# Fifteen lookups instead of twelve, products of two samples at a time

## The edit

Tables 1, 5 and 7 (1,250 rows, ten chunks each) are looked up instead of gathered: 15 lookups, 11 gathered tables, 44 gathers in groups of four, four and three. After each gather GpSimd fills a buffer that nothing reads, and it waits for the previous fill before the next. Ten of the twelve groups are turned beside the lookups, in the banks of `ps_gram`; two follow in the tail, in `ps_z`. `xt` is padded to 32 columns a sample and the samples are reordered, so that one matmul multiplies two samples: 64 rows by 54 columns, of which the two diagonal blocks are used. `gram` is one piece instead of two and stands ahead of the second half of layer 1; VectorE transposes its blocks with four instructions, one for each band of 32 rows. To find room, the weights of layer 2 and the two dense blocks of layer 1's weights are loaded later, into buffers that the lookups leave, and the dense rows are loaded a second time in the new order.

```diff
-ONEHOT_TABLES = [4, 10, 11, 17, 19, 20, 24, 25, 3, 0, 8, 14]
+ONEHOT_TABLES = [4, 10, 11, 0, 17, 19, 1, 20, 24, 5, 25, 3, 7, 8, 14]
 VP = 125
-CHUNKS = [8] * 9 + [10] + [8] * 2
+CHUNKS = [8] * 3 + ([10] + [8] * 2) * 4
...
-UNITS = [[0], [1, 2], [3, 4], [5, 6], [7, 8], [9], [10, 11]]
+UNITS = [[0], [1, 2], [3], [4, 5], [6], [7, 8], [9], [10, 11], [12], [13, 14]]
...
-GROUP_SIZES = [4, 4, 3, 3]
+GROUP_SIZES = [4, 4, 3]
...
-AFTER_LOOKUP = [[], [], [], [0], [1], [2], [3], [4], [5], [6, 7], [8], []]
-IN_GRAM = [9]
+AFTER_LOOKUP = [[], [], [], [0], [1], [2], [3], [4], [5], [], [6], [7], [8], [9], []]
+IN_GRAM = []
 IN_GAP = []
 BEFORE_GRAM = [[], [], []]
-AFTER_LAYER2 = [[10, 11, 12], [13, 14, 15], []]
+AFTER_GRAM = [[10], [], []]
+AFTER_LAYER2 = [[11], [], []]
...
+EARLY_GROUPS = sum(len(groups) for groups in AFTER_LOOKUP)
+POSITIONS = np.arange(B).reshape(B // (2 * NPAD), 2, NPAD // RUN, RUN).transpose(0, 2, 1, 3).ravel()
...
-        xt = sb("xt", [P, B // RUN, N, RUN], F32)
+        xt = sb("xt", [P, B // RUN, NPAD, RUN], F32)
+        xt_rows = xt[:, :, :, :].rearrange("p q n r -> p (q n) r")
...
-        ps_rows = bank("ps_rows", 2)
-        ps_gram = bank("ps_gram", 2)
+        ps_gram = bank("ps_gram", 4)
         ps_z = bank("ps_z")
         ps_h2 = bank("ps_h2")
-        SPB = NPAD // 2
+        SPB = NPAD // 4
+        def rows_bank(g):
+            return ps_gram[:, g % 2, :] if g < EARLY_GROUPS else ps_z[:, 0, :]
...
+        unread = sb("unread", [P, 256], F32)
+        unread_written = sem("unread_written")
...
+            for i, u in enumerate((NU - 3, NU - 2)):
+                sp.wait_ge(onehot_ready, BEFORE_UNIT[u] + COMPARED[u])
+                sp.wait_ge(distance_ready, u + 1)
+                sp.dma_start(w1_dense[i], w1[:, ZC + i, :]).then_inc(w1_dense_landed, 16)
+            sp.wait_ge(part_ready[LOW], 2 * ((NOH - 1) // TABLE_RING * TABLE_RING + 1))
             sp.dma_start(w2_sb[:, :, :], w2).then_inc(layers_landed, 16)
...
                     ).then_inc(group_landed[g], 16)
+                    if paced:
+                        pool.wait_ge(unread_written, paced)
+                    paced += 1
+                    pool.memset(unread[:, :], 0.0).then_inc(unread_written, 1)
...
-            def turn_group(g):
+            def turn_group(g, z_turns=0):
                 t, features = GROUPS[g]
-                if g >= 2:
+                if g >= EARLY_GROUPS:
+                    pe.wait_ge(group_copied, g)
+                    if z_turns:
+                        pe.wait_ge(z_copied, z_turns)
+                elif g >= 2:
                     pe.wait_ge(group_copied, g - 1)
                 if g == 0:
                     pe.wait_ge(ident_landed, 16)
                 pe.wait_ge(group_landed[g], 16 * len(features))
                 for slot, n in enumerate(features):
-                    last = pe.transpose(ps_rows[:, g % 2, slot * P:(slot + 1) * P],
+                    last = pe.transpose(rows_bank(g)[:, slot * P:(slot + 1) * P],
                                         rows_sb[:, t % ROWS_RING, GATHERED.index(n - 1), :], ident)
                 last.then_inc(group_turned, 1)
...
-            def gram(t, half):
-                if half == 0:
-                    pe.wait_ge(group_copied, GROUPS_UP_TO[t])
-                    pe.wait_ge(lookup_copied, PIECES if t else NOH)
-                    if t == 0:
-                        pe.wait_ge(dense_copied, 1)
-                        pe.wait_ge(gram_zeroed, 1)
-                    else:
-                        pe.wait_ge(blocks_turned, t)
-                for s in range(SPB):
-                    for j in range(P // NPAD):
-                        b = t * P + j * NPAD + half * SPB + s
-                        x = xt[:, b // RUN, :, b % RUN]
-                        last = pe.matmul(ps_gram[j * NPAD:j * NPAD + N, half, s * N:(s + 1) * N], x, x,
+            def gram(t):
+                pe.wait_ge(group_copied, max(GROUPS_UP_TO[t], EARLY_GROUPS))
+                pe.wait_ge(lookup_copied, PIECES if t else NOH)
+                if t == 0:
+                    pe.wait_ge(dense_copied, 1)
+                    pe.wait_ge(pads_zeroed, 1)
+                else:
+                    pe.wait_ge(blocks_turned, t)
+                for s in range(NPAD):
+                    for j in range(2):
+                        q = (t * P + 2 * NPAD * j) // RUN + s // RUN * 2
+                        last = pe.matmul(ps_gram[2 * NPAD * j:2 * NPAD * (j + 1), s // SPB, s % SPB * 2 * N:(s % SPB + 1) * 2 * N],
+                                         xt_rows[:, q * NPAD:(q + 2) * NPAD, s % RUN], xt[:, q:q + 2, 0:N, s % RUN],
                                          start=True, stop=True)
-                if half == 1:
-                    last.then_inc(gram_done, 1)
+                last.then_inc(gram_done, 1)
...
-            gram(0, 0)
+            gram(0)
             for g in IN_GRAM:
                 turn_group(g)
-            gram(0, 1)
             lookup(NOH - 1, 1)
             for g in IN_GAP:
                 turn_group(g)
-            turn_z(0, range(ZC))
             for k in range(2):
                 layer1_dense(0, k)
+            turn_z(0, range(ZC))
             for t in range(TILES - 1):
                 layer1_pairs(t, 0)
                 for g in BEFORE_GRAM[t]:
-                    turn_group(g)
-                gram(t + 1, 0)
+                    turn_group(g, t + 1)
+                gram(t + 1)
+                for g in AFTER_GRAM[t]:
+                    turn_group(g, t + 1)
                 layer1_pairs(t, 1)
-                gram(t + 1, 1)
                 for half in range(2):
                     layer2(t, half)
                 for g in AFTER_LAYER2[t]:
-                    turn_group(g)
+                    turn_group(g, t + 1)
                 if t < TILES - 2:
-                    layer1_dense(t + 1, 0)
+                    for k in range(2):
+                        layer1_dense(t + 1, k)
                     turn_z(t + 1, range(ZC))
-                    layer1_dense(t + 1, 1)
             t = TILES - 1
...
-            dve.memset(ps_gram[:, :, 0:SPB * N], 0.0).then_inc(gram_zeroed, 1)
+            dve.memset(xt[:, :, N:, :], 0.0).then_inc(pads_zeroed, 1)
...
-                blocks = ps_gram[:, :, 0:SPB * N].rearrange("p k (s m) -> p m k s", m=N)
-                if t < TILES - 1:
-                    dve.transpose(zz[:, 0:N, :], blocks).then_inc(blocks_turned, 1)
-                    dve.wait_ge(blocks_turned, t + 1)
-                else:
-                    dve.transpose(zz[:, 0:FIRST_ROWS, :], blocks[:, 0:FIRST_ROWS]).then_inc(blocks_turned, 1)
-                    dve.transpose(zz[:, FIRST_ROWS:N, :], blocks[:, FIRST_ROWS:N]).then_inc(blocks_turned, 1)
-                    dve.wait_ge(blocks_turned, t + 2)
+                blocks = ps_gram[:, :, 0:SPB * 2 * N].rearrange("p k (s i m) -> p i m k s", i=2, m=N)
+                for j in range(P // NPAD):
+                    rows = slice(j * NPAD, (j + 1) * NPAD)
+                    last = dve.transpose(zz[rows, 0:N, :], blocks[rows, j % 2])
+                last.then_inc(blocks_turned, 1)
+                dve.wait_ge(blocks_turned, t + 1)
...
```

More of the change, by code:

```diff
@@ L62 @@
 UNIT_RING = 2
+NU = len(UNITS)
 IDROW_RING = 3
@@ L93 @@
 assert sum(GROUP_SIZES) == len(SOURCES)
-AFTER_LOOKUP = [[], [], [], [0], [1], [2], [3], [4], [5], [6, 7], [8], []]
-IN_GRAM = [9]
+AFTER_LOOKUP = [[], [], [], [0], [1], [2], [3], [4], [5], [], [6], [7], [8], [9], []]
+IN_GRAM = []
 IN_GAP = []
 BEFORE_GRAM = [[], [], []]
-AFTER_LAYER2 = [[10, 11, 12], [13, 14, 15], []]
+AFTER_GRAM = [[10], [], []]
+AFTER_LAYER2 = [[11], [], []]
 ORDER = sum(AFTER_LOOKUP, []) + IN_GRAM + IN_GAP
 for _t in range(TILES - 1):
-    ORDER += BEFORE_GRAM[_t] + AFTER_LAYER2[_t]
+    ORDER += BEFORE_GRAM[_t] + AFTER_GRAM[_t] + AFTER_LAYER2[_t]
+TURNED_BEFORE_Z = [len(sum(AFTER_LOOKUP, []) + IN_GRAM + IN_GAP)]
+for _t in range(TILES - 1):
+    TURNED_BEFORE_Z.append(TURNED_BEFORE_Z[-1] + len(BEFORE_GRAM[_t] + AFTER_GRAM[_t] + AFTER_LAYER2[_t]))
 assert ORDER == list(range(len(GROUPS)))
@@ L127 @@
 FIRST_COPIES = sum(at < P for _, _, at in TRIANGLE)
-FIRST_ROWS = FIRST_COPIES * TRI
 BY_VECTOR = len(TRIANGLE) - 2
@@ L152, in packed_w1, with build @@
     return np.ascontiguousarray(np.stack(chunks, axis=1))
-def build(nc, dense_by_column, ids, ids_by_table, tables, w1, w2, columns, identity, out):
+def build(nc, dense_by_column, dense_by_position, ids, ids_by_table, tables, w1, w2, columns, identity, out):
     with ExitStack() as ctx:
@@ L165, in build @@
         row_id = sb("row_id", [P, ROW_COLUMNS], F32)
-        distance = sb("distance", [VP, 2, B], F32)
+        distance = sb("distance", [P, 2, B], F32)
         first_abs = sb("first_abs", [P, 1], F32)
@@ L177, in build @@
         onehot = sb("onehot", [VP, UNIT_RING, SLOTS, B], F32R)
-        zz = table_sb[:, 0, 0:(N + 1) * NPAD].rearrange("p (m n) -> p m n", n=NPAD)
```

(61 more changed lines are left out.)

## The computation

```python
e = jnp.stack([tbl_0[ids[:, 0]], tbl_1[ids[:, 1]], ...], axis=1)          # 512 x 26 x 128
combined = jnp.concatenate([dense_features[:, None, :], sparse_features], axis=1)
interactions = jnp.einsum('bnd,bmd->bnm', combined, combined)
interactions_flat = interactions[:, _TRIU_I, _TRIU_J]                      # i < j: 351
z = jnp.concatenate([dense_features, interactions_flat], axis=1)
h = jnp.concatenate([z, r_dense_features], axis=1)                         # 607
h = jnp.maximum(h @ W_top1 + b_top1, 0.0)                                  # 607 -> 512
h = jnp.maximum(h @ W_top2 + b_top2, 0.0)                                  # 512 -> 256
y = h @ W_top3                                                             # 256 -> 1
```

## Where the time went without the edit

| | |
|---|---|
| time, median of 3 runs | 112.02 us (111.97 to 112.25) |
| the profiled execution's own time | 113.0 us |
| its span, first to last instruction | 111.2 us |
| TensorE busy | 102.6 us (92%) |
| VectorE busy | 58.2 us (52%) |
| ScalarE busy | 50.6 us (46%) |
| GpSimd busy | 56.6 us (51%), 56 gathers |
| TensorE's share of the chain that ended last | 72% |
| moved by DMA | 13.96 MB, mean 126 GB/s |
| granted TensorE clock | 1.000 |

### Profiler output for the unedited kernel

One profiled execution on the slowest core, in us unless ns is written; L12 is line 12 of the kernel. 1 busy time (PEld: TensorE's weight loads), 2 busy tenths in 40 slices (PEclk: granted clock), 3 DMA queues, 4 the chain that ended last, 5 costly groups with the idle time before them and its releaser, 6 DMA issues.

```text
span 111.2 us, 3511 instructions
## 1 busy us (share of the span) xinstructions
PE 102.6 (92%) x1525; PEld 85.5 (77%) x1525; DVE 58.2 (52%) x124; ACT 50.6 (46%) x104; POOL 56.6 (51%) x64
## 2 busy tenths in 40 slices
PE   5997898999999999999989789998999979999991
PEld 2364665688888888888888779997899969997970
DVE  3889899989999997897200420036002700242020
ACT  3642998588695775878402032005420172004530
POOL 2677777777777777877777677773000000000000
PEclk9999999999999999999999999999999999999999
DMA  3899999999999999982222122222000000000000
GB/s 74 251 267 254 242 262 251 233 246 236 230 244 234 225 230 251 356 320 79 53 69 55 53 47 63 60 53 47 6 6 0 6 0 0 6 6 6 0 0 1
DMA packets 5535, 13.96 MB, mean 126 GB/s; under 512 B 1712, under 2 KB 2100, under 8 KB 5392
## 3 DMA queue, kind: packets, MB, share of 16 engines
q1 hardware_dynamic: 3558, 9.88, 35.3%
q0 software_dynamic: 1792, 3.67, 13.4%
q10 hardware_dynamic: 170, 0.18, 0.7%
HBM read 13.73 MB, written 0.00 MB: 124 GB/s over the span
## 4 chain that ended last, share of the span: by engine, by line
PE 72%; DVE 8%; DMA 8%; ACT 6%; issue 3%; SPq 1%; ACTq 0%
PE ps_a L354 31%; PE ps_gram L389 15%; PE ps_a L427 11%; DVE onehot L543 6%; DMA table_sb<-tbl 6%; PE ps_h L443 5%; PE ps_rows L368 5%; DVE part_sb L552 2%; DMA idrow<-ids_by_table 2%; PE ps_a L416 2%; ACT table_sb L673 2%; ACT part_sb L607 1%; PE ps_h L457 1%; ACT xt L635 1%; ACT table_sb L654 1%
## 5 line engine op out<-in xcount | busy, mean ns | idle before, releaser
L328 POOL DMA_INDIRECT rows_sb<-tbl,ids_sb x56 | 56.0, 1001 | 18.8 <-issue 16.8
L354 PE MATMUL ps_a<-onehot,part_sb 125*128 125x512 f32 (+2 forms) x212 | 49.4, 385 | 2.1 <-ACT part_sb L607 1.4
L354 PEld LDWEIGHTS ps_a<-onehot,part_sb 125*128 125x128 f32 x212 | 37.4, 188 | 10.8 <-ACT part_sb L607 2.1
L543 DVE TENSOR_SCALAR onehot<-idrow,row_id 125x1024 fp32r<-125x1024 int16 (+1 forms) x51 | 31.7, 677 | 2.9 <-DMA idrow<-ids_by_table 2.1
L389 PE MATMUL ps_gram<-xt 128*27 128x27 f32 x1024 | 17.0, 229 | 1.1 <-issue 1.1
L389 PEld LDWEIGHTS ps_gram<-xt 128*27 128x27 f32 x1024 | 15.8, 150 | 2.3 <-issue 1.4
L593 DVE TENSOR_SCALAR table_sb<-ps_a,columns_sb 128x128 f32<-128x128 f32 x8 | 2.4, 347 | 28.8 <-PE ps_a L427 28.8
L552 DVE TENSOR_TENSOR part_sb<-table_sb,part_sb 125x512 fp32r<-125x512 f32 (+1 forms) x24 | 16.0, 691 | 1.9 <-ACT part_sb L607 1.7
L607 ACT CAST part_sb<-table_sb 125x1024 fp32r<-125x1024 f32 (+2 forms) x13 | 13.0, 1004 | 4.7 <-DMA table_sb<-tbl 4.7
L628 ACT COPY xt<-ps_a 128x512 f32<-128x512 f32 (+2 forms) x13 | 7.2, 554 | 16.5 <-PE ps_a L354 16.4
L427 PE MATMUL ps_a<-table_sb,w_sb 128*128 128x128 f32 x96 | 12.9, 282 | 0.3
(11 more groups left out here) (35 smaller groups left out, 37.0 us busy)
## 6 DMA issues: line engine op xcount, KB each, us to landing
table_sb<-tbl SPq DMA_DIRECT2D x11, 448.0 KB
idrow<-ids_by_table SPq DMA_DIRECT2D x5, 256.0 KB, 9.4
w_sb<-w SPq DMA_DIRECT2D x1, 1280.0 KB, 12.7
rows_sb<-tbl,ids_sb POOLq DMA_INDIRECT x56, 7.3
table_sb<-tbl SPq DMA_DIRECT2D x1, 560.0 KB
table_sb<-tbl SPq DMA_DIRECT2D x10, 52.0 KB
w_sb<-w SPq DMA_DIRECT2D x1, 512.0 KB, 11.9
dense_sb<-dense_by_column SPq DMA_DIRECT2D x1, 256.0 KB, 11.6
```

Source lines behind the costliest of these rows:

```text
L328: pool.indirect_dma_start(rows_sb[:, t % ROWS_RING, GATHERED.index(f), :], None, tables[f], bass.IndirectOffsetOnAxis(ids_sb[:, t, f:f + 1 ...
L354: last = pe.matmul(ps_a[:, (h + piece) % 2, a:b], parts_sb[part][:, w, c * D:(c + 1) * D], unit_onehot(u, c)[:, member, a:b], start=(part ...
L543: dve.tensor_scalar(unit_onehot(u, c), idrow[0:VP, w, 0:n, :], row_id[0:VP, first + c:first + c + 1], None, ALU.is_equal).then_inc(onehot_ ...
```

## Timing with the edit

Slower: a run takes 41.8% more time than it did.

The kernel after takes 158.79 us (median of 10 runs, 157.59 to 159.77) against 112.01 us before (median of 10): 1.418 times as long, 95% interval 1.412 to 1.424. An execution over 1.5% longer than the fastest of the same kernel is left out of every median here. The forecast was 126.5 us in a range of 118 to 132. The profiled execution took 157.85 us for a span of 155.9.

The account below looks back on a forecast made before the run. The prediction took TensorE to set the end almost throughout. Products' start 72 + tail 54.4 - 3.6 tail work removed - 2 on products + 7 stalls = 127.8 us of span; leaning lower for lighter gather traffic, it forecast 126.5 us, range 118 to 132.

Parts of the forecast that it names:

- Three lookups more: Lookups ahead of the products: 60 matmuls add 14.6 us to TensorE's queue, so products start near 72 us instead of 56.80.
- The fills: Memset between gathers: it only paces GpSimd; the last groups may land just in time; no time added.
- The products would take about 15 us: Pair products in the tail: nearer 15 us than 8.5, against 17.0 before, a saving of 2 us.
- Its own three factors: Pair products: half as many instructions, twice the columns streamed, two row bands overlapping instead of four; expected nearer 15 us.
- The four transposes: VectorE in the tail: 864 elements each, 4.3 us for four, stalling TensorE near 2.5 us per tile, 7 in all.
- The strongest way to faster: Products keep 16.6 ns, quarter transposes cost a quarter, earlier table transfers close about 4 us of waits: 111 us; faster 0.06.

## Afterwards

### Why the prediction was wrong

The direction was right, the size far off: a rise of 14.5 us was forecast and one of 46.8 measured. Three runs divide the 46.8: with fifteen lookups and fewer gathers alone, products and transposes as before and no fills, the kernel took 124.21 us, 12.2 above before; with the pair products and their transposes as well 152.87 us, 28.7 more; the fills added the last 5.9. **The main cause is the pairs, and in them first the products: 31.7 us instead of 17.0, though half as many instructions. TensorE's waits for VectorE's transposes and packing come next, 9.1 us.**

- *Three lookups more would put the products off by about 15 us, to 72 us.* The added work was about right: without the fills the products start at 69.91 us. With them they start at 77.81.
- *The fills, GpSimd's writes of an unread buffer after each gather, only pace GpSimd.* This step failed. While GpSimd fills, VectorE's comparisons slow down: those of 512 ids take 575 ns with the fills and 479 without, those of 1024 take 883 and 754. VectorE was busy for 34.73 of 35 us in the lookups, so the products start 7.9 us later: TensorE's waits in the lookups are 5.6 us instead of 1.4, and their matmuls are busy for 61.5 us instead of 58.5, with the granted clock at 0.66 from 30 to 35 us, after TensorE was busy for 2.97 of the 5 us ahead. About 2 of the 7.9 us are made up later, where the run without the fills had the lower clock. The Trainium skill, "SBUF — State Buffer", section "SBUF: two separate sides", says that VectorE (in some modes) and GpSimd take turns on a shared pair of ports, and that the first to start holds it for its whole instruction. The rows agree in that comparisons slow beside the fills and recover without them; which mode they ran in no row shows. They do not agree on who is held up: comparisons of 1024 ids that had begun about 0.24 us before a fill took 1.11 to 1.12 us (0.745 us in the mean where no fill overlapped), and that fill took its shortest time, 0.33 us.
- *The products would take about 15 us, since half as many instructions stream twice the columns and two bands overlap instead of four.* This step failed, by 16.7 us, more than half of the miss (155.9 us of span against a sum of 127.8). Its own three factors, multiplied, give 17.0 / 2 x 2 x 2 = 34 us, near the 31.7 measured; it did not multiply them: the first two alone give 17, so 15 leaves nothing for the lost overlap. It was also wrong on which columns count. With half the stream the products took 31.5 us, the same; at a granted clock of 0.54 they ran 18.0 instructions a microsecond and at 1.00 17.7. So the 64 weight columns set the distance of 62 ns, not the stream. How much bands in turn can hide was seen in the kernel before: with its bands one after the other, the same 1024 instructions took 49.6 us instead of 17.0 (48.4 ns each, not 16.6). Made of products 32 rows wide in four bands, the same pairs took 27.6 us with twice the instructions. About 10 of the 62 ns come from reading the weights in steps of 16 bytes: from neighbouring addresses they took 51.4 ns. The Trainium skill, "SBUF — State Buffer", the same section, says that accesses which cross to another 16-byte line pay a penalty; this agrees in direction.
- *Whether the two bands of 64 rows overlap* is not settled by these times, but the starts in the traces bear on it. With the bands one after the other, products start singly, 51 ns apart (median); the pairs start two at a time, every 120 ns; with neighbouring weights two every 98; as four bands of 32 rows four every 104. An estimate from these starts: a band needs 1.8 to 1.9 ns for each column of the larger operand that it reads in steps of 16 bytes (27, 64, 54 and 54 columns). By it the two bands of 64 rows do overlap, and the pairs are dear because a product keeps its band for 120 ns instead of 51 and only two bands share the time. That fits these runs but is not shown: 64-row bands one after the other were not tried.
- *The four transposes take 4.3 us and stall TensorE near 2.5 us for each of three tiles, 7 in all.* The transposes came out as forecast, 1.08 us each and 4.35 for four. The 7.0 us of waits before three turns of `z` agree in sum, in part by luck: the three are 0.7, 3.0 and 3.3 us. TensorE waits another 2.1 us, not in the forecast, before the last tile's first chunk. Another 2.2 us of waits for `z`'s copies (0.3 us before) were not in the sum: with the dense products ahead of the turn, nothing is left to run during the copy.
- *Not in the sum at all*: TensorE's granted clock. After a wait of 3.27 us it fell to 0.54, and twelve matmuls took 2.82 us instead of 1.58; the kernel before, without such waits, kept 1.000. That the waits alone lower it is not shown: after one of 2.95 us it did not fall, and in the run with half the stream it was 0.65 from 77 to 84 us while TensorE was busy throughout.
- *The strongest way to faster* needed products at 16.6 ns an instruction and transposes at a quarter of the time. They took 61.9 ns and the full time.

Summed by these terms, from the forecast sum of 127.8 us of span: start +5.8, products +16.7, waits for blocks +2.1, waits for copies +1.9, clock +1.2 give 155.5; the span is 155.9. That they close does not prove each term; runs of their own bear on the first two alone.

### What to carry to other kernels

Price a small product in the very order of bands that is meant to stay, by busy time divided by the count. When a change alters the bands' width or number, work out both factors: what one product costs in a band that nothing hides (48.4 ns here for 27 columns, against 16.6 with four bands in turn), and how many bands are left to take turns. A transpose split by partitions costs the full time for each part (4 x 1.08 us here), so what pays is fewer elements in a partition. GpSimd work that nobody waits for still has a price where VectorE has no time left.

### What the runs showed of the hardware

- Four bands of 32 rows in turn ran 2.9 times as fast as the same bands one after the other (17.0 and 49.6 us for 1024 instructions), with all 128 rows of the array summed in every product. The Trainium skill, "TensorE: Matmul & The Clock Gate", Part 3, says that weight loads overlap running products only where the row group differs. Here all products share the row group and differ in the column group alone, and the measurement decides: products with their loads overlap there too.
- The pair products ran 18.0 instructions a microsecond at a granted clock of 0.54 (near the level of 1.2 GHz) and 17.7 at 1.00 (2.4 GHz), while twelve matmuls of 128 columns went from 1.58 to 2.82 us at 0.54.
- The slowing went both ways: the fills themselves, of one size, took from 325 to 860 ns (minimum, median and maximum in the line's own view), and all 18 that took over 400 ns overlap a comparison:

```profile
L365 POOL MEMSET unread<- x44: 325/336/860, 4.3 to 77.9; 128x256 f32 x44
```
